# Last chunk of an adaLN block: squares of the last two tiles summed on TensorE, residual added from SBUF, plain stores

**Profile.** How to read it: one execution, slowest core, us unless ns; L and a number is a source line. 1 busy time by engine, 2 the same in 40 slices (tenths; PEclk the granted TensorE clock), 3 DMA queues, 4 the chain that set the end, 5 groups by cost and what they waited for, 6 DMA issues and landing times.

```text
span 2050.6 us, 27033 instructions
## 1 busy us (share of the span) xinstructions
PE 1888.5 (92%) x9062; PEld 905.6 (44%) x9062; DVE 1571.7 (77%) x2465; ACT 1116.5 (54%) x1754; POOL 427.4 (21%) x441
## 2 busy tenths in 40 slices
PE   6551689999999999999999999999999999999996
PEld 4431334444444444444444444444444444444442
DVE  6859888786969697877879696968778796969532
ACT  5674474737465564747374745546473737455431
POOL 3322302121212122121211111222212111212211
PEclk8665799999999999999999999999999999999998
DMA  6421022332333242423324232424242232323233
GB/s 208 159 67 31 31 62 62 92 63 72 74 87 66 69 91 52 100 54 94 69 63 80 82 72 69 85 54 100 51 100 63 70 73 82 72 61 73 62 73 51
DMA packets 74344, 155.84 MB, mean 76 GB/s; under 512 B 8769, under 2 KB 16961, under 8 KB 74306
## 3 DMA queue, kind: packets, MB, share of 16 engines
q0 software_dynamic: 27136, 83.90, 21.4%
q1 hardware_dynamic: 47170, 71.46, 10.2%
HBM read 54.67 MB, written 33.55 MB: 43 GB/s over the span
## 4 chain that ended last, share of the span: by engine, by line
PE 79%; ACT 5%; DVE 2%; issue 2%; POOL 0%; DMA 0%; ACTq 0%; POOLq 0%; DVEq 0%
PE PG L460 20%; PE PU L460 20%; PE Y L470 20%; PE PX L323 9%; PE PX L400 8%; ACT ev L599 3%; PE PX L374 1%; ACT ra L641 1%; PE PX L482 1%; ACT rb L643 1%; DVE rfg L1096 0%; DMA hid<-sqr 0%; ACT sqr L717 0%; POOL hid L1314 0%; DVE q_sum L887 0%
## 5 line engine op out<-in xcount | busy, mean ns | idle before, releaser
L460 PE MATMUL PG<-h,wgu 128*128 128x512 f16 x2048 | 491.7, 380 | 0.4 <-ACT hid L707 0.4
L460 PE MATMUL PU<-h,wgu 128*128 128x512 f16 x2048 | 485.2, 380 | 2.5 <-DVE wgu L960 2.0
L470 PE MATMUL Y<-wpr,hr 128*128 128x512 bf16 x2048 | 486.4, 380 | 0.0
L714 ACT ACTIVATE hr<-hb 128x512 f16<-128x512 f32 x256 | 160.5, 627 | 360.5 <-DVE hb L1150 360.2
L707 ACT ACTIVATE hid<-PG 128x512 f32<-128x512 f32 x256 | 151.7, 592 | 360.1 <-PE PG L460 359.8
L460 PEld LDWEIGHTS PG<-h,wgu 128*128 128x128 bf16 x2048 | 196.8, 98 | 249.9 <-DVE h L1009 23.8
L460 PEld LDWEIGHTS PU<-h,wgu 128*128 128x128 bf16 x2048 | 200.6, 98 | 239.4 <-DVE wgu L960 2.9
L470 PEld LDWEIGHTS Y<-wpr,hr 128*128 128x128 f16 x2048 | 199.8, 99 | 237.9 <-DVE ev L1173 7.4
L1150 DVE TENSOR_TENSOR hb<-PU,hid 128x512 f32<-128x512 f32 x256 | 175.5, 686 | 143.5 <-PE PU L460 140.9
L1305 POOL TENSOR_TENSOR tick<-tick 128x1 f32<-128x1 f32 x128 | 65.6, 512 | 916.8 <-ACT sqr L717 813.6
L1155 DVE TENSOR_TENSOR hr<-hb,hr 128x512 f16<-128x512 f32 x256 | 174.9, 683 | 47.1 <-ACT hr L714 47.1
(11 more groups left out here) (184 smaller groups left out, 2422.9 us busy)
## 6 DMA issues: line engine op xcount, KB each, us to landing
hid<-sqr POOLq DMA_DIRECT2D x128, 512.0 KB, 4.5
z<-in_L_attn_x_dram SPq DMA_DIRECT2D x32, 512.0 KB, 4.1
x1n<-in_L_attn_x_dram SPq DMA_DIRECT2D x32, 512.0 KB, 4.0
out_dram<-x1n SPq DMA_DIRECT2D x32, 512.0 KB, 2.8
sqr<-in_L_ffn_w_gate_up_dram SPq DMA_DIRECT2D x32, 256.0 KB, 3.7
out_dram<-yb POOLq DMA_DIRECT2D x16, 512.0 KB, 5.6
out_dram<-ev POOLq DMA_DIRECT2D x16, 512.0 KB, 7.4
sqr<-in_L_ffn_w_proj_dram SPq DMA_DIRECT2D x16, 256.0 KB, 3.0
```

What stands on the lines that cost most here:

```text
L460: last = mm(bank[:, :], wgu[:, k, up * H + hm * P:up * H + (hm + 1) * P], h2[:, p, k, :], start=k == p == 0, stop=k == KD - 1 and p == 1)
L470: last = mm(Y[j][:, :], hr[:, hm % 4, p, j * P:(j + 1) * P], wpr[:, hm, :], start=hm == p == 0, stop=hm == HM - 1 and p == 1)
L714: A(hr[:, hm % 4, 0, :], hb[:, hm % 2, :], ACT.Copy).then_inc(sg["hid_hi"], 1)
```

**Starting point.**

- time, median of 3 runs: 2049.26 us (2048.27 to 2051.1)
- profiled execution: its own time / span: 2052.3 us / 2050.6 us
- busy: PE / DVE / ACT / POOL: 92% / 77% / 54% / 21%
- granted TensorE clock, mean: 0.956 of full speed
- shares of the chain that ended last: PE 79%, ACT 5%, DVE 2%, issue 2%
- weight load of the sums of squares (L482), median of 128: 192 ns
- square of the last tile (L717), start and length: 2024.65 us, 0.61 us
- DMA to the output, issue to landing, least / median / most: 2.8 / 5.1 / 8.6 us

**Reference program.**

```python
h = _layernorm(x) * (1 + cb) + sb          # x: already x + ga * recurrence
gate, up = jnp.split(jnp.einsum('bsd,hd->bsh', h, wq_gu), 2, axis=-1)
h = jax.nn.silu(gate) * up                 # 2048 hidden values per token
inv = rsqrt(jnp.mean(h * h, axis=-1, keepdims=True) + eps)
out = x + gb * jnp.einsum('bsh,dh->bsd', h * inv, wq_p)
```

**Change tried.** Only the last chunk's path differs; the loop over the other chunks is as it was. For the last chunk the accumulating DMA of tiles 14 and 15 is left out: TensorE sums over `ssum` and over the two slots of `sqr` that hold these tiles, with three matmuls per group of 128 tokens that accumulate in PSUM. The halves of `ssum` are added as soon as the DMA of tiles 12 and 13 has landed. After the four scaled tiles are made, VectorE adds x from SBUF to tiles 1 and 3 and GpSimd to tiles 0 and 2, and SyncE stores each of the four with a plain DMA, once the stores of x have landed. New semaphores (`last_sum`, `last_sum_v`, `last_out`) are left out below.

```diff
@@ -309,7 +309,15 @@
                     load_x1(i + 2)
             iterations(sp, iteration)
             sp.wait_ge(sg["x1_stored"], 16 * B * CHUNKS)
-            sp.wait_ge(sg["out_added"], 16 * B * CHUNKS)
+            for j in range(NT):
+                if j % 2:
+                    sp.wait_ge(sg["last_sum_v"], (j + 1) // 2)
+                else:
+                    sp.wait_ge(sg["last_sum"], j // 2 + 1)
+                at = (CHUNKS - 1) * SEQ + j % JB * P
+                sp.dma_start(out[j // JB, at:at + P, :], yo[j]).then_inc(sg["last_out"], 16)
+            sp.wait_ge(sg["last_out"], 16 * NT)
+            sp.wait_ge(sg["out_added"], 16 * B * (CHUNKS - 1))
 
 
         @block.tensor
@@ -476,10 +484,16 @@
 
                     if i_is(i, CHUNKS):
                         pe.wait_ge(sg["rms"], RMS * (CHUNKS - 2) + 1)
+                        pe.wait_ge(sg["hid_sq"], HM * c)
                     else:
                         pe.wait_ge(sg["t2_free"], KD * (i + 1))
+                    parts = [ssum[:, 0, :]]
+                    if i_is(i, CHUNKS):
+                        parts += [sqr[:, 2, :], sqr[:, 3, :]]
                     for j in range(NT):
-                        last = mm(PX[0][:, j:j + 1], ssum[:, 0, j * P:(j + 1) * P], ones[:, :], start=True, stop=True)
+                        for n, v in enumerate(parts):
+                            last = mm(PX[0][:, j:j + 1], v[:, j * P:(j + 1) * P], ones[:, :],
+                                      start=n == 0, stop=n == len(parts) - 1)
                     last.then_inc(sg["ssq_done"], 1)
 
                 def spread_peaks():
@@ -1254,6 +1268,10 @@
                         rms_polish()
                         for j in range(NT):
                             finish(j)
+                        if i_is(i, CHUNKS):
+                            for j in (1, 3):
+                                dve.wait_ge(sg["y_free"], NT * (c - 1) + j + 1)
+                                V.tensor_tensor(yo[j], yo[j], x1n[:, j, :], ALU.add).then_inc(sg["last_sum_v"], 1)
                     if i_is(i, -1) and hm == 15:
                         find_peaks()
                     if a2 and hm == 15:
@@ -1310,7 +1328,7 @@
                         G.dma_start(ssum, pair).then_inc(sg["sum_done"], 16)
 
                 def add_halves():
-                    pool.wait_ge(sg["sum_done"], SUMS * c)
+                    pool.wait_ge(sg["sum_done"], SUMS * c - (16 if i_is(i, CHUNKS) else 0))
                     G.tensor_tensor(ssum[:, 0, :], ssum[:, 0, :], ssum[:, 1, :], ALU.add).then_inc(sg["sum_whole"], 1)
 
                 def residual(j):
@@ -1325,6 +1343,10 @@
                     pool.wait_ge(sg[name], n)
                     G.tensor_tensor(nw[:, which, 1, :], nw[:, which, 0, :], mhalf[:, :], ALU.pow)\
                      .then_inc(sg[name + "_root"], 1)
+
+                def last_sum(j):
+                    pool.wait_ge(sg["y_free"], NT * (c - 1) + j + 1)
+                    G.tensor_tensor(yo[j], yo[j], x1n[:, j, :], ALU.add).then_inc(sg["last_sum"], 1)
 
                 def finish(b):
                     pool.wait_ge(sg["y_free"], NT * (c - 1) + JB * (b + 1))
@@ -1340,8 +1362,12 @@
                     if prev and hm == 1:
                         add_halves()
                         root("rms", 2, c - 1, RMS * (c - 1) + 1)
-                        for bb in range(B):
-                            finish(bb)
+                        if i_is(i, CHUNKS):
+                            last_sum(0)
+                            last_sum(2)
+                        else:
+                            for bb in range(B):
+                                finish(bb)
                     if a1 and hm == 11:
                         root("ln1", 0, b, LN * b + NT + 7)
                     if a2 and hm == 13:
@@ -1350,7 +1376,7 @@
                         if hm == 12:
                             for j in range(NT):
                                 residual(j)
-                    if f and hm % 2:
+                    if f and hm % 2 and not (i_is(i, CHUNKS - 1) and hm == HM - 1):
                         add_squares(hm)
             iterations(pool, iteration)
 
```

**Estimate beforehand.** TensorE bounds 92% of the span, but the closing chain sets the end. Earlier finish (3.1 us full clock, 1.1 half) plus 3.6 us from stores gave 6.7 or 4.7; 5.9 was taken: 2043.4 us, range 2040.5 to 2046.0.

**Effect.** Run time stayed within half a per cent, down by 0.47%.

| | before | after |
|---|---|---|
| time, median | 2048.93 us (6 runs, 2048.27 to 2051.35) | 2041.24 us (6 runs, 2038.42 to 2044.53) |
| ratio after / before, 95% interval | | 0.9953, 0.9942 to 0.9964 |
| profiled execution: its own time / span | 2052.3 / 2050.6 us | 2044.53 / 2042.8 us |
| start of the last 16 projections in a row ("the mark") | 2023.19 us | 2025.36 us |
| from the mark to the finish on VectorE | 13.55 us | 9.70 us |

The ratio is worth 9.6 us of the time before (7.4 to 11.9 by its interval), against 5.9 forecast. On the 2049.26 us that the forecast started from, it gives 2039.6 us, just under the range that began at 2040.5. The two medians by themselves give less, 7.7 us (0.9962), at the upper end of that interval.

The account below looks back on a forecast made before the run.

Parts of the forecast that it names:

- the wait ahead of the last sums: Last chunk, before tile 15's projection: TensorE idles for the last accumulating DMA and GpSimd's halves; the change removes this wait.
- the last stores: After the finish starts: four overlapping 256 KB plain stores, with finishes and adds, land in about 7.2 us instead of 10.8.
- its sums of 4.7 and 6.7: Total saving at the kernel's end: 4.7 us with the clock at half, 6.7 us with it full.
- The 3.1 us of ending stay: Close of the program after the last landing: its 3.1 us were taken as unchanged.
- 0.192 us per weight load: Last sums of squares on TensorE: 24 weight loads take 4.6 us, or 5.3 us at the slow rate.
- the prediction's own half-clock case: Tile 15's projection at half clock: the finish starts at 2035.6 us, 1.1 us earlier than before.
- the idling had cost clock: Before the change, tile 15's projection: clock granted at 0.50 after the idle time, 3.45 us for eight matmuls.
- The landing: From start of the finish to last landing: 4.2 us of finishes and adds, about 7.2 us in all, 3.6 us saved.
- The way to a slower kernel: Half clock through longer sums, then queued stores landing 8.6 us after issue: end about 2050.3 us; slower given 0.03.
- its two cases: Start of the finish on VectorE: 3.1 us earlier if the clock stays full, 1.1 us earlier at half clock.

**Why the prediction was too small.**

The direction was right, and so were the two places that it named: the wait ahead of the last sums and the last stores. The size was not. The forecast took 5.9 us, between its sums of 4.7 and 6.7, and the ratio of 0.9953 is 9.6 us (10.0 in the traces from the start of the last 16 projections on).

**The main cause of the gain is that the end of the kernel no longer waits for GpSimd's DMAs and GpSimd's closing.** Of the 10.0 us in the traces, 3.85 come from the sums of squares, which no longer wait for the last accumulating DMA of squares; 3.4 from the last stores, which land sooner; and 2.7 from the end of the program, which no longer waits for GpSimd's last instruction, its DRAIN. Two runs show the halves of the change alone. With only the stores changed (residual added in SBUF, plain stores from SyncE) the ratio was 0.9970; with only the sums changed (squares of the last two tiles summed by TensorE without the accumulating DMA) it was 0.9979. Together these are 10.4 us beside the 9.6 of the whole, the same within the intervals.

**The step that failed most was the ending, which the forecast left as it was ("The 3.1 us of ending stay").** These are the microseconds from the last landing to the end of the span. Counted from where SyncE sees the landing, they fell from 3.0 to 0.3 us: 2.7 of the missing 4. The forecast had taken them for a fixed close of the program, without a reason. They were GpSimd's closing DRAIN: before, it ended at 2050.4 us, 2.8 us after the last landing at 2047.6, and everything waited for it. The closing DRAINs of TensorE and VectorE ended within about 0.1 us of their last work. Now GpSimd's last work is an add that ends at 2038.5, its drain ends at 2041.6, and the last landing at 2042.5 hides it. With the same plain stores issued by GpSimd, the drain ended 2.9 us after the landing again, the span ended 3.7 us later, and the kernel took 0.9972 of the time before in place of 0.9953. One add of 0.19 us on GpSimd after the last landing put 3.3 us back in one run; whether the wait alone would have done so is open.

The Trainium skill, on the page "VectorE: DVE Perf Modes", section "The DRAIN you can't avoid", tells two kinds of DRAIN apart, a flush after each VectorE instruction and a boilerplate one of about 12 ns that all five engines have. SyncE's closing DRAIN here is of that second length (13 ns), GpSimd's is not (10.65 us before, 4.4 after); for what a closing DRAIN costs, the measurement decides.

**The sums were priced too high: 0.192 us per weight load, 4.6 us for 24 (5.3 at the slow rate); they took 2.76.** This term was mis-sized. The price was the recorded length of one load, but in the trace the loads overlap each other and the matmuls, and the length is not the spacing. The trace of before had the spacing in an earlier chunk, at the full clock:

```profile
394.19 0.95 PE L482 MATMUL PX<-ones,hid 128*128 128x1 f32 x8
395.00 1.89 PE L470 MATMUL Y<-wpr,hr 128*128 128x512 bf16 x8
```

Eight in 0.95 us are 0.12 each, 2.9 us for 24. The Trainium skill, on "TensorE: Matmul & The Clock Gate", section "Back-to-back issue gap", says the same, that the spacing is set by load and matmul pipelined together; this trace agrees (0.115 us spacing against loads of 0.192). The finish started 3.85 us earlier, where the prediction had 1.1 (half clock) to 3.1 (full). It started so early although the last projection ran near half clock; the prediction's own half-clock case, with 2.76 in place of 5.3 us, gives 3.6.

**The clock was left open, and both cases came.** After the change the last projection took 3.25 us (granted clock 0.55 of full speed over that stretch, so for most of it at 1.2 GHz, the lower of its two levels); with the sums alone, and the same order on TensorE, it took 1.89. Of the four traces with 24 sums, three show the fall, towards the end of the sums, and the fourth does not; it moves the finish by 1.4 us (9.70 against 8.27 us after the start of the 16 projections). The forecast's reading that before the change the idling had cost clock is likely but rests on one trace: with TensorE kept busy by unused matmuls during the wait, sums and projection ran at full clock, the finish started 2.3 us earlier, and the ratio was 0.9991 (0.9981 to 1.0000).

**The landing came out right, in part by luck.** From the start of the finish to the last landing the prediction had 3.6 us saved; 10.9 us became 7.4, 3.4 less. But it had 4.2 us of finishes and adds and 3.0 more until the landing. In the trace the last store was issued 4.9 us after the start of the finish and landed 2.5 us later. The first of VectorE's two adds, beside an add of GpSimd, took 1.32 us, the second 0.68, where both had been priced at 0.7. Two causes share the saving: with plain stores still on GpSimd the landing came 8.3 us after the start of the finish, so some 2.6 us belong to accumulation, the larger DMAs and their place in the chain, which were not taken apart, and 0.9 to the issuing engine.

**The way to a slower kernel, which the forecast gave a chance of 0.03, did not come.** It asked for stores that land 8.6 us after issue; they landed in 2.0 and 2.4 us.

Term by term, forecast and measured in the trace: finish earlier by 2.3 (taken between its two cases) and 3.85; landing 3.6 and 3.4; ending 0 and 2.7.

**What to carry to other kernels.**

Look at each engine's closing instructions, not only at the last landing: here the program ended when the slowest engine had drained, and GpSimd needed some 3 us after its last work, so its last work belongs early and the last stores on another engine. Price a burst of small matmuls by the spacing of a burst in the trace, never by the length of one. A last step on TensorE that waits for a DMA can pay twice, for the wait and for a clock that falls in it (2.3 us here, from one trace).

**What the runs showed of the hardware that was not expected.**

- GpSimd's closing DRAIN ended 2.8 to 2.9 us after the last landing of a DMA of its own queue, and 3.1 to 3.3 us after the end of a plain add (2038.5 to 2041.6 in the whole change). SyncE's took 13 ns, and those of TensorE and VectorE ended within about 0.1 us of their last work.
- A stretch of one-column matmuls that left TensorE no idle time did not always hold the clock: one execution had 1.00 through the projection behind it, in three others it fell towards the end of the stretch, and the projection ran at 0.53 to 0.57.
- A plain store of 256 KB issued by SyncE landed in 2.0 to 2.4 us, by GpSimd in 2.4 to 2.8 us (medians of two each).
